# Index counts by one-hot products, token quantising on three engines, and two issuers in the setup of a two-layer gated cross-attention kernel

## Chip, core and metric

The kernel runs on one core of a Trainium2 chip, in one launch. The metric is the device time of that launch in microseconds (us). TensorE (PE) multiplies matrices into PSUM, VectorE (DVE), ScalarE (ACT) and GpSimd (POOL) work on SBUF and PSUM, SyncE (SP) issues most DMA transfers. Each engine runs its own list of instructions in order, and semaphores make one wait for another.

## What is computed

A residual stream x (32 x 56 tokens of 256 values) goes through two layers. Each adds a gated cross-attention on 32 x 1500 context rows and a gated feed-forward part. Layer 0's feed-forward part is the one whose preparation changes:

```python
def _reorder_quantize_x(x, idx):
    scale = jnp.max(jnp.abs(x)) / GLOBAL_DIV
    xr = (x / scale)[:, idx]
    scale_x = jnp.max(jnp.abs(xr), axis=1, keepdims=True) / FP8_MAX
    return _fp8(xr / scale_x), scale_x, scale
def _qlinear(qx, scale_x, scale, W, idx, out_idx=None):
    Wr = W[:, idx]
    w_scale = jnp.max(jnp.abs(Wr), axis=1, keepdims=True) / FP8_MAX
    qw = _fp8(Wr / w_scale)
    y = qx * scale_x @ (qw * w_scale).T * scale
    ...
x = x + tanh(g_xattn[0]) * _L0_xattn_ref(_layernorm(x), ctx_1024, ...)
x = x + tanh(g_ffn[0]) * _L0_ffn_ref(_layernorm(x), w_gate, w_up, w_down, up_reorder_index, down_reorder_index)
x = x + tanh(g_xattn[1]) * _L1_xattn_ref(_layernorm(x), ctx_1024, ...)
x = x + tanh(g_ffn[1]) * _L1_ffn_ref(_layernorm(x), ...)
```

An index list may name a feature several times or never. The kernel therefore counts how often each feature is named (`up_count`, `down_count`), makes a mask of the named ones (`up_mask`, `down_mask`) for the row maxima, and multiplies the weights by the counts.

## The kernel before

Tokens lie as 16 tiles of 112 (two batch rows) by 256. The program is a row of blocks; all engines meet at a block's end, so a block lasts as long as its slowest engine. They are `setup`, `layer0_attention`, `ffn_prepare`, `ffn_run`, `layer1_attention`, `moe_route` and `moe_experts`. The order inside a block is written out by hand, engine by engine.

**setup** (from L441). x is normalised and turned, eight groups of queries are computed, and DVE splits each into `q_hi` and `q_lo` (L587, L589, semaphore `q_read`). SP then copies them by DMA into `q_stack`: 12 issues for half h=0 once `q_read` is 4, then the first context rows (`load_rows`, four issues, after `q_full` 8, since `rows_raw` lies over `normed_t`), then 12 issues for half h=1 once `q_read` is 8. In `layer0_attention`, PE's first work on the rows is L856, and POOL's `diagonal` (L1152) waits for all 24 stacks.

**ffn_prepare** (from L1293). SP loads the index lists and five weight arrays. POOL gathers the gate and up weights by the down indices, 12 indirect DMAs (L1351). DVE counts: the index row is spread over the partitions by PE, compared with each partition's feature number (`equal`, L1490) and added up (L1493); masks come back as rows through `spread_column` (a diagonal on DVE, a product on PE). Then DVE quantises the three weight arrays (L1526 to L1290), spreads their scales, and normalises the tokens (L348 to L368). In `weight_products` PE, ACT and POOL meanwhile multiply layer 1's weights; POOL's part are the splits `qk_lo` and `vo_lo` (L1356, L1358). DVE then multiplies the turned weights by the counts (L1556) and quantises the tokens in four quarters `q` of four tiles, all on DVE: mask (L1564), row maximum (L1566), two small operations, scaling (L1573, four instructions), and `round_fp8`, which has four steps: the exponent bits (L1284), a bound and a product (L1286), an addition (L1288), and the subtraction that writes `qx` (L1290). PE turns each `qx` quarter (L1429) and ACT copies it to `qx_t` (L1465). `ffn_run` starts behind that.

Of the kernel before, what the change touches and what calls it, by code (L numbers as in the profile page):

```python
# [216 lines left out]
def make_persistent(k):  # L217
# [31 lines left out]
    with ExitStack() as s:  # L249
        k.probs = [k.sbuf(s, f"probs{i}", [P, 2, HALF]) for i in range(2)]  # L250
        with ExitStack() as s1:
            k.heads_n = k.sbuf(s1, "heads_n", [P, QT, DC])
            k.heads_hi, k.heads_lo = (k.sbuf(s1, n, [DC, HEADS, 2, SEQ], F16) for n in ("heads_hi", "heads_lo"))
        with ExitStack() as s0:
            k.values_a = k.sbuf(s0, "values_a", [CH0, CHUNKS, HEADS * VW])
            k.rows_raw = k.sbuf(s0, "rows_raw", [CH0, CHUNKS, DC])
# [184 lines left out]
def setup(k):  # L441
# [10 lines left out]

    with nc.Block() as block:
        @block.sync
        def _(sp):
# [17 lines left out]

            for h in range(2):
                if h == 1:
                    sp.wait_ge(q_full, 8)
                    load_rows(k, sp, 0)
                sp.wait_ge(q_read, 4 * (h + 1))
                for p in range(4):
                    for part, src in enumerate((k.q_hi, k.q_hi, k.q_lo)):  # L480
                        sp.dma_start(k.q_stack[32 * part:32 * part + 32, 4 * h + p, :],
                                     src[32 * p:32 * p + 32, h, :]).then_inc(k.q_stacked, 16)
# [149 lines left out]
        def _(a):  # L632
# [7 lines left out]
            for n in range(9):  # L640
# [10 lines left out]
                if n >= 1:  # L651
# [553 lines left out]
IC = 6  # L1205
# [14 lines left out]
def ffn_memory(k, s):  # L1220
    sb = lambda name, shape, dt=F32: k.sbuf(s, name, shape, dt)
    k.up_row_i = sb("up_row_i", [1, D], I32)
    k.down_row_i = sb("down_row_i", [1, INNER], I32)
    k.up_row = sb("up_row", [1, D])
    k.down_row = sb("down_row", [1, INNER])
    k.down_col = sb("down_col", [P, IC], I32)
    k.ones = sb("ones", [P, P])
    k.feature_i = sb("feature_i", [P, IC], I32)
    k.feature = sb("feature", [P, IC])
# [19 lines left out]
    with ExitStack() as prep:  # L1249
# [4 lines left out]
        k.equal = k.sbuf(prep, "equal", [P, INNER])  # L1254
        k.idx_b = k.sbuf(prep, "idx_b", [P, INNER])
# [37 lines left out]
def ffn_prepare(k):  # L1293
# [9 lines left out]
    (ld, gathered, consts, own_p, casts, counted, spread, wq_done, turned, turned_read, tok_read,  # L1303
     x_done, scales, ld_w) = k.sems(*("f0_" + n for n in (
         "ld", "gathered", "consts", "own_p", "casts", "counted", "spread", "wq_done",
         "turned", "turned_read", "tok_read", "x_done", "scales", "ld_w")))
    (ld1, w_turned, w_copied, w_full, w_read, qk_copied, qk_split) = k.sems(*("w1_" + n for n in (
        "ld", "turned", "copied", "full", "read", "qk_copied", "qk_split")))

# [11 lines left out]
    with nc.Block() as block:  # L1321
        @block.sync
        def _(sp):
            one = lambda v: v.rearrange("(o d) -> o d", o=1)
            up, down = i["L0_ffn_up_reorder_index"], i["L0_ffn_down_reorder_index"]
            sp.dma_start(k.down_col[:, 0:IC - 1], down[0:5 * P].rearrange("(c p) -> p c", p=P),
                         allow_slow_non_contiguous=True).then_inc(ld, 16)
            sp.dma_start(k.down_col[0:ITAIL, IC - 1:IC], down[5 * P:INNER].rearrange("(p o) -> p o", o=1)
                         ).then_inc(ld, 16)
            sp.dma_start(k.up_row_i[:, :], one(up)).then_inc(ld, 16)  # L1330
            sp.dma_start(k.down_row_i[:, :], one(down)).then_inc(ld, 16)
            sp.dma_start(k.wd[:, :, :], i["L0_ffn_w_down"].rearrange("(c p) n -> p c n", p=P)
                         ).then_inc(ld_w, 16)
# [6 lines left out]
        def _(g):  # L1340
            g.memset(k.ones[:, :], 1.0).then_inc(consts, 1)
            g.iota(k.feature_i[:, :], [[P, IC]], base=0, channel_multiplier=1).then_inc(consts, 1)
            for w in (k.wg, k.wu):
                g.memset(w[:, IC - 1, :], 1.0).then_inc(own_p, 1)
            g.memset(k.qd[:, :, INNER:IPAD], 0.0).then_inc(consts, 1)
            g.wait_ge(ld, 64)
            g.wait_ge(own_p, 2)
            for w, name in ((k.wg, "L0_ffn_w_gate"), (k.wu, "L0_ffn_w_up")):
                for c in range(IC):
                    n = chunk(c)  # L1350
                    g.indirect_dma_start(w[0:n, c, :], None, i[name], bass.IndirectOffsetOnAxis(  # L1351
                        ap=k.down_col[0:n, c:c + 1], axis=0)).then_inc(gathered, 16)
# [7 lines left out]
            g.wait_ge(qk_split, 2 * HEADS)  # L1360

        def weight_products(pe):

            pe.wait_ge(ld1, 64)
            for h in range(HEADS + 1):
                if h < HEADS:
                    if h >= 2:
                        pe.wait_ge(w_copied, h - 1)
                    else:
                        pe.wait_ge(scales, 1)  # L1370
# [19 lines left out]
        def _(pe):  # L1390

            pe.wait_ge(casts, 3)
            pe.matmul(k.bank(0, (0, P), D), k.ones_row[:, :], k.up_row[:, :], start=True, stop=True)
            for h in range(2):
                last = pe.matmul(k.bank(1 + h, (0, P), IHALF), k.ones_row[:, :],
                                 k.down_row[:, h * IHALF:(h + 1) * IHALF], start=True, stop=True)
            last.then_inc(spread, 1)

            pe.wait_ge(consts, 3)
            n = 0  # L1400
            for _name, count, _dst in spreads(k):
                if _name == "gate_scale":
                    weight_products(pe)
# [19 lines left out]
            for q in range(NT // 4):  # L1423
                pe.wait_ge(x_done, q + 1)
                for c in range(DK):
                    pe.wait_ge(turned_read, 2 * DK + IC)
                    at_least(pe, tok_read, n - (2 * DK + IC) - 1)
# [7 lines left out]
        def _(a):  # L1435
# [24 lines left out]
            norm.scalar(a)  # L1460
            n = 2 * DK + IC
            for q in range(NT // 4):
                for c in range(DK):
                    a.wait_ge(turned, n + 1)
                    a.activation(k.qx_t[:, c, q * 4 * TT:(q + 1) * 4 * TT], turn_bank(k, n)[:, 0:4 * TT],  # L1465
                                 ACT.Identity).then_inc(tok_read, 1)
# [3 lines left out]
        def _(v):  # L1470
            chain = Chain(v, k)
            v.wait_ge(ld, 64)
            v.wait_ge(consts, 3)
            v.tensor_copy(k.up_row[:, :], k.up_row_i[:, :]).then_inc(casts, 1)
            v.tensor_copy(k.down_row[:, :], k.down_row_i[:, :]).then_inc(casts, 1)
            v.tensor_copy(k.feature[:, :], k.feature_i[:, :]).then_inc(casts, 1)
            v.wait_ge(casts, 3)
            v.wait_ge(spread, 1)

            for size, pieces, count in ((D, DK, k.up_count), (INNER, IC, k.down_count)):  # L1480
                if size == D:
                    src = k.bank(0, (0, P), D)
                    chain.mark(v.tensor_copy(k.idx_b[:, 0:D], src))
                else:
                    for h in range(2):
                        chain.mark(v.tensor_copy(k.idx_b[:, h * IHALF:(h + 1) * IHALF],
                                                 k.bank(1 + h, (0, P), IHALF)))
                chain.settle()
                for c in range(pieces):
                    chain.mark(v.tensor_scalar(k.equal[:, 0:size], k.idx_b[:, 0:size],  # L1490
                                               k.feature[:, c:c + 1], None, ALU.is_equal))
                    chain.settle()
                    chain.mark(v.tensor_reduce(count[:, c:c + 1], k.equal[:, 0:size], AX.X, ALU.add))  # L1493
                    chain.settle()
            n = 0

            def spread_column(name, column, pieces, dst, rows):

                nonlocal n
                for c in range(pieces):  # L1500
                    if n >= 2:
                        v.wait_ge(counted, n - 1)
# [3 lines left out]
                v.wait_ge(counted, n)  # L1506
# [4 lines left out]
            spread_column("up_count", k.up_count, DK, k.up_mask, P)  # L1511
            chain.mark(v.tensor_scalar(k.up_mask[:, :], k.up_mask[:, :], 1.0, None, ALU.min))
            chain.settle()
            spread_column("down_count", k.down_count, IC, k.down_mask, P)
            chain.mark(v.tensor_scalar(k.down_mask[:, :], k.down_mask[:, :], 1.0, None, ALU.min))
            chain.settle()
# [1287 lines left out]
```

## Time and profile before

| what | us |
|---|---|
| median of three runs | 3266.1 (3265.81 to 3267.85) |
| the profiled execution | 3267.14 |
| its span in the profile | 3265.4 |

| busy share of the span | PE | DVE | ACT | POOL |
|---|---|---|---|---|
| whole program | 88% | 72% | 65% | 39% |

The shares are means over stages with different limits. `setup` fills the first 73.6 us of the span; `ffn_prepare` lies from 1433 to 1568 us, and there PE is idle for most of the time. A timeline row reads: start in us, duration in us (from the first start to the last end where it merges several), engine, source line, operation, output and inputs, count, and in brackets the idle time ahead of it and what ended it. SPq stands for issues of SP's DMA queue.

### The profile page before, as it was taken

To read this page: it belongs to the slowest core of one execution; us is meant where nothing else is said; L and a number is where in the kernel's file an instruction comes from. 1 tells how busy PE (TensorE), PEld (TensorE's weight loads), DVE (VectorE), ACT (ScalarE), POOL (GpSimd) and SP (SyncE) were. 2 spreads that over 40 slices of the span, in tenths; PEclk is the share of its full clock that TensorE was granted. 3 is DMA by queue.
4 is the path that set the end of the run, shared out by engine and by line. 5 is a ranking of instruction groups with operands and counts; after the bars stand their busy time and mean duration, and the time that the engine had idled before them with its cause. 6 is when DMAs were issued, how large, how long until landed. Compare 5 with 4: busy or idle time off the path is not lost. (4 is left out here: it accounts for less than half of the span.)

```text
span 3265.4 us, 88342 instructions
## 1 busy us (share of the span) xinstructions
PE 2867.9 (88%) x34652; PEld 2067.8 (63%) x34652; DVE 2355.4 (72%) x3424; ACT 2119.1 (65%) x2820; POOL 1264.3 (39%) x720
## 2 busy tenths in 40 slices
PE   4899999999999999964449899999999999999839
PEld 2466666666666666643234677777777777777729
DVE  4566666666666666658876788888878888888646
ACT  3677777777777777732334676666666666667626
POOL 2222222222222222223430555555555555555522
PEclk8899999999999999976669999999999999999969
DMA  4333333332333333230013211111111111111054
GB/s 103 76 77 80 77 78 79 77 80 72 79 79 79 79 79 79 70 107 0 0 32 147 104 51 51 51 51 52 51 52 45 50 51 52 51 52 47 1 179 140
DMA packets 137840, 225.51 MB, mean 69 GB/s; under 512 B 22323, under 2 KB 98645, under 8 KB 136153
## 3 DMA queue, kind: packets, MB, share of 16 engines
q1 hardware_dynamic: 134905, 214.79, 23.3%
q8 instruction: 285, 4.67, 0.6%
q0 software_dynamic: 2528, 5.05, 0.5%
q14 instruction: 122, 1.00, 0.1%
HBM read 117.78 MB, written 22.27 MB: 43 GB/s over the span
## 5 line engine op out<-in xcount | busy, mean ns | idle before, releaser
L2301 POOL TENSOR_TENSOR probs_lo<-probs,probs_hi 125x896 f16<-125x896 f32 x384 | 735.3, 1915 | 659.4 <-ACT probs_hi L2120 659.4
L2114 ACT ACTIVATE probs<-shifted,mask_bias 125x896 f32<-125x896 f32 x384 | 400.2, 1042 | 404.5 <-DVE shifted L2161 380.2
L1062 DVE TENSOR_REDUCE maxima<-psum 112x1 f32<-112x496 f32 (+1 forms) x1024 | 509.7, 544 | 170.7 <-PE psum L841 167.5
L2225 DVE CUSTOM_DVE_ANT_0 masked<-psum,bias_row 128x1500 bf16<-128x1500 f32 x224 | 385.3, 1720 | 169.8 <-PE psum L1969 161.5
L1169 POOL TENSOR_TENSOR kc<-kc,krs 128x1536 f32<-128x1536 f32 x64 | 220.3, 3442 | 738.0 <-ACT krs L999 738.0
L2016 PE MATMUL psum<-rows_hi,probs_hi 125*128 125x129 f16 x2688 | 478.3, 221 | 19.3 <-DVE rows_all L2169 8.4
L2020 PE MATMUL psum<-rows_hi,probs_lo 125*128 125x129 f16 x2688 | 477.1, 221 | 0.0
L2018 PE MATMUL psum<-rows_lo,probs_hi 125*128 125x128 f16 x2688 | 476.3, 220 | 0.0
L2161 DVE TENSOR_TENSOR shifted<-psum,shift 125x896 f32<-125x896 f32 x384 | 417.3, 1087 | 47.2 <-PE psum L2001 46.4
L1015 ACT ACTIVATE probs<-psum 124x896 f32<-124x896 f32 x384 | 354.9, 924 | 135.5 <-PE psum L827 135.4
L2120 ACT ACTIVATE probs_hi<-shifted,mask_bias 125x896 f16<-125x896 f32 x384 | 394.3, 1027 | 0.0
L2001 PE MATMUL psum<-q_hi,ctx_hi 128*125 128x448 f16 x768 | 277.1, 361 | 37.4 <-DVE shifted L2161 27.7
L841 PE MATMUL psum<-key_hi,q_block 128*112 128x496 f16 (+1 forms) x768 | 280.1, 401 | 30.0 <-DVE maxima L1062 27.7
L2016 PEld LDWEIGHTS psum<-rows_hi,probs_hi 125*128 125x128 f16 x2688 | 263.0, 98 | 61.5 <-issue 23.0
L827 PEld LDWEIGHTS psum<-q_diag,key_stack 128*124 128x124 f16 (+1 forms) x3328 | 241.5, 133 | 65.1 <-issue 28.8
L2018 PEld LDWEIGHTS psum<-rows_lo,probs_hi 125*128 125x128 f16 x2688 | 264.1, 98 | 23.2 <-issue 0.2
L2001 PE MATMUL psum<-q_hi,ctx_lo 128*125 128x448 f16 x768 | 271.5, 354 | 0.0
L2001 PE MATMUL psum<-q_lo,ctx_hi 128*125 128x448 f16 x768 | 271.5, 354 | 0.0
L2020 PEld LDWEIGHTS psum<-rows_hi,probs_lo 125*128 125x128 f16 x2688 | 263.0, 98 | 0.0
L827 PE MATMUL psum<-q_diag,key_stack 128*124 128x112 f16 (+1 forms) x3328 | 254.3, 220 | 8.4 <-ACT probs L1015 4.4
L865 PE MATMUL psum<-ctx_t,wk 128*128 128x496 f32 x384 | 201.1, 608 | 14.6 <-ACT ksq L978 14.6
L876 PE MATMUL psum<-wv,ctx_t 128*124 128x256 f32 x768 | 205.2, 390 | 0.3 <-ACT values_a L986 0.3
(399 smaller groups left out, 5664.9 us busy)
## 6 DMA issues: line engine op xcount, KB each, us to landing
key_stack<-key_hi SPq DMA_DIRECT2D x512, 96.0 KB
key_stack<-key_lo SPq DMA_DIRECT2D x256, 96.0 KB
rows<-in_ctx_dram SPq DMA_DIRECT2D x32, 750.0 KB
bias_row<-bias_scratch SPq DMA_DIRECT2D x32, 750.0 KB, 4.1
rows_raw<-in_ctx_dram SPq DMA_DIRECT2D x96, 248.0 KB
w<-in_L_ffn_w_dram SPq DMA_DIRECT2D x16, 1024.0 KB, 10.1
q_hi_scratch<-q_stage_hi SPq DMA_DIRECT2D x4, 1792.0 KB, 5.7
q_lo_scratch<-q_stage_lo SPq DMA_DIRECT2D x4, 1792.0 KB, 10.1
```

Source lines behind the costliest of these rows:

```text
L827: last = pe.matmul(dst[:, (m % 4) * TT:(m % 4 + 1) * TT], k.key_stack[odd][:, m, b, cols], k.q_diag[odd][:, m, :, :], start=True, stop=True)
L1015: a.activation(k.probs[j % 2][0:CH0, :, :], scores_bank((0, CH0)), ACT.Exp, scale=SCALE0 / (UP * UP)).then_inc(exp_done, 1)
L1062: last = v.tensor_reduce(k.maxima[:, m, c:c + 1], k.bank(maxima_bank(m, b), (0, TT), hi - lo, lo), AX.X, ALU.max)
L2001: last = pe.matmul(dst, ctx, q[odd][:, h * HALF:(h + 1) * HALF], start=(n == 0), stop=(n == 2))
L2016: pe.matmul(dst[:, t // 3, at:at + DC + 1], p_hi, rows_hi, start=(j == 0 and t % 3 == 0), stop=False, skip_group_check=True)
L2018: pe.matmul(dst[:, t // 3, at:at + DC], p_hi, rows_lo, start=False, stop=False, skip_group_check=True)
L2020: last = pe.matmul(dst[:, t // 3, at:at + DC + 1], p_lo, rows_hi, start=False, stop=(j == CHUNKS - 1), skip_group_check=True)
L2114: a.activation(k.probs[j % 2][0:CH1, :, :].rearrange("p h c -> p (h c)"), src, ACT.Exp, bias=bias, scale=SCALE1 / (UP * UP)).then_inc(p_do ...
L2120: a.activation(k.probs_hi[j % 3][:, :], src, ACT.Exp, bias=bias, scale=SCALE1 / (UP * UP)).then_inc(hi_done, 1)
L2161: v.tensor_tensor(k.shifted[j % 2][:, :, :], k.banks(S, 2, (0, CH1), HALF), k.shift1[odd][0:CH1, :].rearrange("p (h c) -> p h c", h=2), AL ...
L2225: v.tensor_tensor_reduce(k.masked[:, :, :], shared(3, (0, P), SPAN1), k.bias_row[:, :, :], 1.0, -3e38, ALU.add, ALU.max, k.max_f[:, m:m + ...
L2301: g.tensor_tensor(k.probs_lo[j % 3][:, :], k.probs[j % 2][0:CH1, :, :].rearrange("p h c -> p (h c)"), k.probs_hi[j % 3][:, :], ALU.subtrac ...
```

## The change

1. **Setup.** `rows_raw` and `values_a` change places in memory, so `rows_raw` lies over `normed` and no longer over `normed_t`. SP loads the first rows as soon as the turned tokens are copied (`norm.wait_all`), ahead of all stacks. Of the h=1 stacks SP issues quarters 0 and 1 and ACT quarters 2 and 3 (6 issues each).
2. **Index counts.** The index lists are loaded as columns only. DVE makes one-hot rows in bf16 (`equal[p, j] = (index p == j)`), two buffers; PE multiplies them by ones and adds up in PSUM, which gives the counts as rows on all partitions. The masks are one `min` each from PSUM, and eight small products turn row 0 of the counts into columns. `weight_products` follows at once on PE. DVE and PE now wait for all five weight loads (`ld1` 80), where DVE waited for `wd` alone.
3. **Token quantising.** The mask product and the subtraction that writes `qx` go to POOL, the scaling by `inv_x` to ACT (`scale_rows`), the rest stays on DVE, which finds the next quarter's scales ahead of the three steps of this one.

```diff
-            k.values_a = k.sbuf(s0, "values_a", [CH0, CHUNKS, HEADS * VW])
             k.rows_raw = k.sbuf(s0, "rows_raw", [CH0, CHUNKS, DC])
+            k.values_a = k.sbuf(s0, "values_a", [CH0, CHUNKS, HEADS * VW])
...
+            norm.wait_all(sp)
+            load_rows(k, sp, 0)
             for h in range(2):
-                if h == 1:
-                    sp.wait_ge(q_full, 8)
-                    load_rows(k, sp, 0)
                 sp.wait_ge(q_read, 4 * (h + 1))
-                for p in range(4):
...
+                stack_queries(sp, h, range(4) if h == 0 else range(2))
...
+            a.wait_ge(q_read, 8)
+            stack_queries(a, 1, range(2, 4))
...
+            for size, pieces, count_banks in ((D, DK, (3,)), (INNER, IC, (4, 5))):
...
+                        last = pe.matmul(k.bank(bank, (0, P), wide), k.ones_bf[0:rows, :],
+                                         k.equal[0:rows, n % 2, h * wide:(h + 1) * wide],
+                                         start=(c == 0), stop=(c == pieces - 1))
...
+            weight_products(pe)
...
+                    v.tensor_scalar(k.equal[0:rows, n % 2, 0:size], k.feature[0:rows, 0:size],
+                                    k.index_col[0:rows, at + c:at + c + 1], None, ALU.is_equal).then_inc(casts, 1)
...
             v.wait_ge(gathered, 16 * 2 * IC)
-            v.wait_ge(ld_w, 16)
+            v.wait_ge(ld1, 80)
...
+            chain.mark(v.tensor_copy(k.up_count[:, :], k.bank(6, (0, P), DK)))
+            chain.mark(v.tensor_copy(k.down_count[:, :], k.bank(6, (0, P), IC, DK)))
...
+                g.tensor_tensor(k.xm[:, ts, :], k.normed[:, ts, :], mb, ALU.mult).then_inc(x_masked, 1)
...
+                g.tensor_tensor(k.qx[:, ts, :], k.xs[:, ts, :], k.xm[:, ts, :], ALU.subtract).then_inc(x_done, 1)
```

SP's queue at the end of `setup`, before (names are output and input of a DMA):

```order
L481 DMA q_stack<-q_hi 32x1792 x2
L481 DMA q_stack<-q_lo 32x1792
L434 DMA rows_raw<-in_ctx_dram 124x4x128 [waits q_full]
L434 DMA rows_raw<-in_ctx_dram 124x4x128 x2
L437 DMA rows_d<-in_ctx_dram 16x128
L481 DMA q_stack<-q_hi 32x1792 [waits q_read]
```

The same queue now, from the row loads to the block's end:

```order
L434 DMA rows_raw<-in_ctx_dram 124x4x128 [waits copied_v,copied_a]
L434 DMA rows_raw<-in_ctx_dram 124x4x128 x2
L437 DMA rows_d<-in_ctx_dram 16x128
L457 DMA q_stack<-q_hi 32x1792 [waits q_read]
...
L457 DMA q_stack<-q_hi 32x1792 [waits q_read]
L457 DMA q_stack<-q_hi 32x1792
L457 DMA q_stack<-q_lo 32x1792
L457 DMA q_stack<-q_hi 32x1792 x2
L457 DMA q_stack<-q_lo 32x1792
L460 UNCONDITIONAL_BRANCH [waits tails]
```

The row loads moved ahead of the first stack; behind the second wait for `q_read` stand 6 issues where 12 stood. ACT's list ends with the other six.

DVE in one quarter of the token quantising, before:

```order
L1564 TENSOR_TENSOR xm<-normed,up_mask 112x1024
L1566 TENSOR_REDUCE amax_x<-xm 112x4 [waits vec]
L1569 RECIPROCAL inv_x<-amax_x 112x4 [waits vec]
L1570 TENSOR_SCALAR scale_x<-amax_x 112x4
L1573 TENSOR_SCALAR xs<-normed,inv_x 112x256 [waits vec]
L1573 TENSOR_SCALAR xs<-normed,inv_x 112x256 x3
L1284 TENSOR_SCALAR xm<-xs 112x1024 [waits vec]
L1286 TENSOR_SCALAR xm<-xm 112x1024 [waits vec]
L1288 TENSOR_TENSOR xs<-xs,xm 112x1024 [waits vec]
L1290 TENSOR_TENSOR qx<-xs,xm 112x1024 [waits vec]
```

DVE now, the third quarter's scales and the second quarter's three steps:

```order
L1600 TENSOR_REDUCE amax_x<-xm 112x4 [waits f0_x_masked]
L1603 RECIPROCAL inv_x<-amax_x 112x4 [waits vec]
L1604 TENSOR_SCALAR scale_x<-amax_x 112x4
L1606 TENSOR_SCALAR inv_x<-inv_x 112x4 [waits vec]
L1615 TENSOR_SCALAR xm<-xs 112x1024 [waits f0_x_scaled]
L1617 TENSOR_SCALAR xm<-xm 112x1024 [waits vec]
L1619 TENSOR_TENSOR xs<-xs,xm 112x1024 [waits vec]
```

POOL at the end of its list in `ffn_prepare` now, where before nothing stood behind the splits:

```order
L1365 TENSOR_TENSOR vo_lo<-product_up,vo_hi 128x256
L1372 TENSOR_TENSOR xm<-normed,up_mask 112x1024 [waits norm_tile,w1_qk_split]
L1372 TENSOR_TENSOR xm<-normed,up_mask 112x1024 [waits norm_tile] x3
L1376 TENSOR_TENSOR qx<-xs,xm 112x1024 [waits f0_x_magic] x4
L1326 UNCONDITIONAL_BRANCH
```

The two 112x1024 products of each quarter left DVE for POOL, and the four scalings for ACT.

## Rows read from the trace of the kernel before

**Rows 1.** Timeline of SP's queue, end of setup.

```profile
57.06 5.28 SPq L434 DMA_DIRECT2D rows_raw<-in_ctx_dram  x3
...
65.50 1.15 SPq L481 DMA_DIRECT2D q_stack<-q_hi  x2
...
72.41 0.60 SPq L481 DMA_DIRECT2D q_stack<-q_lo  x1
```

**Rows 2.** Timeline of ACT, DVE and POOL in setup and at its end.

```profile
31.75 0.54 ACT L302 ACTIVATE normed_t<-psum 128x448 f32<-128x448 f32 x1 [0.95 <-PE psum L293]
...
60.07 0.63 DVE L589 TENSOR_TENSOR q_lo<-q_all,q_hi 128x448 f16<-128x448 f32 x1
...
73.66 0.16 POOL L1136 MEMSET kc<- 128x64 f32 x1 [58.12 <-POOLq L453]
```

**Rows 3.** Another issuer's DMA in the timeline; a stack's landing among the DMA issues.

```profile
7.08 0.78 POOL L518 DMA_DIRECT2D bias_in<-in_L_xattn_bq_dram  x1
...
q_stack<-q_hi SPq DMA_DIRECT2D x16, 112.0 KB, 2.5
```

**Rows 4.** ffn_prepare: timeline, one gather's landing, one window (ending: clock, DMA share, GB/s).

```profile
1436.06 0.28 DVE L1474 CAST up_row<-up_row_i 1x256 f32<-1x256 int32 x1 [3.54 <-DMA down_row_i<-_down_reorder_index_dram]
...
1461.02 1.76 DVE L1526 TENSOR_TENSOR wtmp<-wg,up_mask 128x1536 f32<-128x1536 f32 x1
...
1451.67 1.20 POOL L1351 DMA_INDIRECT wu<-in_L_ffn_w_up_dram,down_col  x1 [0.30 <-issue]
...
wu<-in_L_ffn_w_up_dram,down_col POOLq DMA_INDIRECT x1, 5.5
...
1456.50:1457.00 0.50, 0.50 (x3) 0.26 (x2) 0.28 (x1) 0.00 (x0) 0.00 (x0) 0.50 0.00 0
```

**Rows 5.** Timeline of DVE and ACT, normalising and the first and last token quarters.

```profile
1524.01 5.26 DVE L368 TENSOR_SCALAR normed<-rows_all,moments,rstd 112x256 f32<-112x256 f32 x16
...
1534.76 1.22 DVE L1564 TENSOR_TENSOR xm<-normed,up_mask 112x1024 f32<-112x1024 f32 x1
...
1558.17 1.22 DVE L1564 TENSOR_TENSOR xm<-normed,up_mask 112x1024 f32<-112x1024 f32 x1
1559.42 1.22 DVE L1566 TENSOR_REDUCE amax_x<-xm 112x4 f32<-112x1024 f32 x1
...
1560.95 1.14 DVE L1573 TENSOR_SCALAR xs<-normed,inv_x 112x256 f32<-112x256 f32 x4
1562.12 0.69 DVE L1284 TENSOR_SCALAR xm<-xs 112x1024 uint32<-112x1024 uint32 x1
...
1564.84 1.22 DVE L1290 TENSOR_TENSOR qx<-xs,xm 112x1024 bf16<-112x1024 f32 x1
...
1566.71 0.98 ACT L1465 ACTIVATE qx_t<-psum 128x448 bf16<-128x448 bf16 x2 [6.83 <-PE psum L1429]
```

**Rows 6.** Groups by line in ffn_run: a POOL product of two 112x704 operands, mean ns.

```profile
L1756 POOL TENSOR_TENSOR hidden<-gate,hidden x16 | 26.9, 1678 | 10.6 <-ACT gate L1727 5.6 <-DVE hidden L1668 5.1
```

**Rows 7.** Timeline of ffn_run: the same DVE operations without and beside POOL.

```profile
1617.19 8.09 POOL L1764 TENSOR_TENSOR q_hidden<-hidden,gate 112x704 bf16 x4 [11.53 <-DVE hidden L1695]
...
1610.50 1.62 DVE L1690 TENSOR_SCALAR gate<-hidden 112x2816 uint32<-112x2816 uint32 x1
...
1616.82 3.08 DVE L1677 TENSOR_REDUCE amax_t<-hidden 112x4 f32<-112x2816 f32 x1
...
1620.03 0.49 DVE L1681 TENSOR_SCALAR scale_t<-amax_t 112x4 f32<-112x4 f32 x1
...
1620.63 3.13 DVE L1690 TENSOR_SCALAR gate<-hidden 112x2816 uint32<-112x2816 uint32 x1
```

**Rows 8.** Timeline at the start of layer1_attention: normalising beside a POOL operation.

```profile
1694.95 1.35 POOL L2293 TENSOR_SCALAR mask_bias<-mask_bias 125x384 f32<-125x384 f32 x1
...
1695.14 5.50 DVE L368 TENSOR_SCALAR normed<-rows_all,moments,rstd 112x256 f32<-112x256 f32 x16
```

**Rows 9.** Timeline of POOL's splits in ffn_prepare, one of 32.

```profile
1471.31 2.18 POOL L1356 TENSOR_TENSOR qk_lo<-product_up,qk_hi 128x256 f16<-128x256 f32 x1
```

More of the change, by code:

```diff
@@ L451, in setup, with stack_queries @@
     GROUP = 4 * TT
+    def stack_queries(eng, h, quarters):
+        for p in quarters:
+            for part, src in enumerate((k.q_hi, k.q_hi, k.q_lo)):
+                eng.dma_start(k.q_stack[32 * part:32 * part + 32, 4 * h + p, :],
+                              src[32 * p:32 * p + 32, h, :]).then_inc(k.q_stacked, 16)
     with nc.Block() as block:
@@ L1360, in _ @@
             g.wait_ge(qk_split, 2 * HEADS)
+            for q in range(NT // 4):
+                ts = slice(4 * q, 4 * q + 4)
+                norm.wait_tiles(g, 4 * q + 4)
+                mb = k.up_mask[0:TT, :].unsqueeze(1).to_broadcast([TT, 4, D])
+                g.tensor_tensor(k.xm[:, ts, :], k.normed[:, ts, :], mb, ALU.mult).then_inc(x_masked, 1)
+            for q in range(NT // 4):
+                ts = slice(4 * q, 4 * q + 4)
+                g.wait_ge(x_magic, q + 1)
+                g.tensor_tensor(k.qx[:, ts, :], k.xs[:, ts, :], k.xm[:, ts, :], ALU.subtract).then_inc(x_done, 1)
         def weight_products(pe):
-            pe.wait_ge(ld1, 64)
+            pe.wait_ge(ld1, 80)
             for h in range(HEADS + 1):
@@ L1390, in _ @@
         def _(pe):
[L1392 to L1399, printed above, removed]
+            pe.wait_ge(consts, 8)
+            n = 0
+            for size, pieces, count_banks in ((D, DK, (3,)), (INNER, IC, (4, 5))):
+                wide = size // len(count_banks)
+                for c in range(pieces):
+                    rows = P if size == D else chunk(c)
+                    pe.wait_ge(casts, 3 + n + 1)
+                    for h, bank in enumerate(count_banks):
+                        last = pe.matmul(k.bank(bank, (0, P), wide), k.ones_bf[0:rows, :],
+                                         k.equal[0:rows, n % 2, h * wide:(h + 1) * wide],
+                                         start=(c == 0), stop=(c == pieces - 1))
+                    last.then_inc(counted, 1)
+                    n += 1
+            pe.wait_ge(casts, 3 + n + 2)
+            for c in range(DK):
+                pe.matmul(k.bank(6, (0, P), 1, c), k.count_row[:, c * P:(c + 1) * P], k.ones[0:1, 0:1],
+                          start=True, stop=True)
+            for c in range(IC):
+                last = pe.matmul(k.bank(6, (0, P), 1, DK + c),
+                                 k.count_row[:, D + c * P:D + (c + 1) * P], k.ones[0:1, 0:1],
+                                 start=True, stop=True)
+            last.then_inc(counted, 1)
+            weight_products(pe)
             n = 0
             for _name, count, _dst in spreads(k):
-                if _name == "gate_scale":
-                    weight_products(pe)
                 for c in range(count):
@@ L1460, in _, with scale_rows @@
             norm.scalar(a)
+            def scale_rows(q):
+                a.wait_ge(x_scale, q + 1)
+                for t in range(4 * q, 4 * q + 4):
+                    a.activation(k.xs[:, t, :], k.normed[:, t, :], ACT.Identity,
+                                 scale=k.inv_x[:, t:t + 1]).then_inc(x_scaled, 1)
             n = 2 * DK + IC
+            scale_rows(0)
             for q in range(NT // 4):
+                if q + 1 < NT // 4:
+                    scale_rows(q + 1)
                 for c in range(DK):
@@ L1477, in _ @@
+            v.tensor_copy(k.index_col[0:ITAIL, DK + IC - 1:], k.down_col[0:ITAIL, DK + IC - 1:]).then_inc(casts, 1)
             v.wait_ge(casts, 3)
[L1478 to L1488, printed above, removed]
-                for c in range(pieces):
[L1490 to L1494, printed above, removed]
+            n = 0
@@ L1495, in _ @@
+            chain.settle()
             n = 0
```

119 lines of the change are left out of this document (64 added, 55 removed).

## Prediction

> **What bounds the kernel now.** The mean busy shares decide nothing here: both edited stages are short ones in which PE mostly waits. So I read stage by stage: first each engine's timeline where a block ends, to see who is released last there, then what DVE does in ffn_prepare and when the DMA engines go quiet.
>
> In setup the last computing engine is DVE: its last `q_lo` ends at 60.07 + 0.63 = 60.70 us [rows 2]. SP is the late one. Its row loads take the queue from 57.06 to 65.50, the twelve h=1 stacks follow, one every 0.63 ((72.41 - 65.50) / 11), and the last issue ends at 73.01 [rows 1]. POOL's first work of the next block starts 0.65 later [rows 2]. So setup ends with SP's issues; the stacks' landing, 2.5 after an issue [rows 3], is not waited for there.
>
> In ffn_prepare DVE is the path from the index lists to the last `qx`. It gets its first list at 1436.06 and counts until 1461.02, when it begins to quantise weights. What that needs besides the masks would be there earlier: the DMA engines are at 0.00 from 1456.5, and the last gather, issued at 1451.67, lands 5.5 later, at 1457.2 [rows 4]. At the end the four token quarters start at 1534.76 and every 7.80 ((1558.17 - 1534.76) / 3); the last subtraction ends at 1566.06 and ACT's last copy at 1567.69 [rows 5].
>
> **Part 1, setup.** The row loads wait for the turned tokens' copies, which end at 32.3 [rows 2], and occupy SP for 8.4 (57.06 to 65.50), so until 41. The h=0 stacks before them ended at 57.06 and so began at 57.06 - 12 x 0.63 = 49.5; the loads are done by then and cost nothing. The h=0 issues end at 57 as before. SP then waits for `q_read` 8 at 60.70, and 6 issues end at 60.70 + 6 x 0.63 = 64.5. ACT, whose own work is done, issues its 6 in the same time if an issue costs it what it costs SP. No row shows an ACT issue; the nearest are SP's (0.60 for one [rows 1]) and POOL's (0.78, [rows 3]), so ACT ends between 64.3 and 65.4. I take SP's price: the last issue ends at 64.5 where it was 73.01, 8.5 less, and I count 8.4 for the new issuer. Lower bound: 12 issues one by one, 60.70 + 7.6 = 68.3, saves 4.7. Behind ACT's six issues only the block's end is queued. The prologue follows at its old distance: the rows have landed long before PE asks for them, and POOL's `diagonal`, the only reader of the stacks, stands behind seven memsets and `blocks`, with its result needed only by the scores behind the whole prologue.
>
> **Part 2, the counts.** The old path on DVE goes. What is left is 15 operations on at most 704 columns; 1024 columns of the dearest kind cost 1.22 [rows 5], so it is under 18 long (by columns, about 10), and lies between 1436 and 1454 beside the weight loads. If that cover were gone it would cost those 10. So DVE begins at the later of two landings: the gather's 1457.2, which moves a little if POOL's bigger iota holds the first gather, and the five loads of `ld1`, which belong to the same busy stretch of the DMA engines. I take 1457.3 where 1461.02 stood, 3.7 less. The bytes are the same, so I see no much earlier end; bounds 1456.5 and 1458.5. Behind DVE's new wait for all five loads only weight work is queued. PE's `weight_products` wait for the same loads and were behind the old counting; they, and POOL's splits, move forward by about as much. Then DVE has two more copies of at most six columns; a small operation takes 0.15 ((1560.95 - 1559.42 - 1.22) / 2 [rows 5]), so 0.3 together. Sum: 3.4 less, bounds 2.3 and 4.5.
>
> **Part 3, the tokens.** Let time run from the first normalising instruction (1524.01 before). Before, the chain is: 5.26 normalising, the turned weights until 10.75, four quarters of 7.80 until 42.05, and 1.63 for the last turn and copies: 43.7 [rows 5].
>
> Now, per quarter, DVE keeps the maximum (1.22) and three small operations, 1.7 together, and three steps, 2.7 (1562.12 to 1564.84) [rows 5]. POOL's product of two 112x1024 operands isn't in the trace; 704 columns take 1.68 [rows 6], which by columns gives 2.44; I take 2.5. ACT's scalings of 256 columns cost at most the copies' 0.49 each [rows 5], 2.0 for four.
>
> POOL does not run beside DVE freely, and the trace shows which operations collide. Beside four POOL products in a row the exponent step on 2816 columns takes 3.13 where it takes 1.62 alone, a four-column operation takes 0.49, and the four POOL products take 8.09 where four times 1.68 is 6.7: they wait for each other. The maximum over 2816 columns takes 3.08 beside them, less than 1.22 for 1024 gives by columns (3.36) [rows 5, 7]. Normalising, with a POOL operation that reaches 1.16 into it, takes 5.50 where it takes 5.26 alone [rows 5, 8]; it is hardly held. The Trainium skill, "SBUF — State Buffer", section "Who interferes with whom", says that DVE and POOL share one pair of ports as an exclusive lock, held for a whole instruction, that reductions never take it, and that products of two SBUF operands and fast single-source operations do. The rows above bear that out for the exponent step and the maximum; whether normalising is such an operation is a rival below.
>
> The chain then: masks run on POOL from 1.4, four times 2.5, until 11.4, under normalising and the turned weights. DVE finds the first scales from 11.0 and the second until 14.4; its three steps end at 17.1 and POOL subtracts until 19.6. DVE meanwhile has the next maximum until 18.3; then its small operations are held until 19.6 and end at 19.9, the three steps at 22.6, POOL's subtraction at 25.1. So a turn is 5.5 long: 2.7 steps, 2.5 subtraction, 0.3 small operations. The third subtraction ends at 30.6. The fourth quarter has no scales left to find: steps until 33.3, subtraction until 35.8, 1.6 for turn and copies, 37.4. ACT's scaling of the third quarter stands behind its copies of the first: 19.6 + 1.6 + 2.0 = 23.2, needed at 19.9 + 5.5 = 25.4; the fourth's ends at 28.7, needed at 30.6. Gain 43.7 - 37.4 = 6.3. Bounds: nothing (rival b), and 9, if POOL and DVE cost each other nothing and DVE's 4.4 per quarter sets the pace (12.7 + 4 x 4.4 + 2.5 + 1.6 = 34.4).
>
> **Sum.** 8.4 + 3.4 + 6.3 = 18.1. The profiled execution took 3267.14 (span 3265.4 and 1.7 around it, which stays), so 3249.0; the median of the runs lies 1.0 below it, so I predict 3248.
>
> **Rivals.** (a) ACT is no second stream: the issues go out one by one and setup ends at 68.3. Gain 4.7 there, 14.4 in all, time 3252. For it: no row shows two such issuers at once. Against: POOL is a second issuer early in setup, and an issue costs it 0.78 at most [rows 3]. Chance 0.12.
>
> (b) POOL's masks hold normalising. By the skill's section above they would, if normalising is a fast single-source operation. As a mechanism here: four tiles take 1.3, then a mask takes 2.5 in which DVE gets little done, and only then come the next four tiles. Three of the four masks so cost 2.1 each, 6.3, and eat part 3. Time 3266.1 - 11.8 = 3254. Against: in [rows 8] the first tile alone would then have waited for 1.16. Chance 0.13.
>
> (c) POOL's operations stretch beside DVE, and the kernel gets slower. By its 256 columns a split should take 0.61; beside DVE's long products one took 2.18 [rows 9], 3.6 times as much. All four masks stand ahead of the first subtraction on POOL, so with P for one of these operations the subtractions begin at 1.4 + 4P, and the end comes at 1.4 + 4P + 4P + 3 x 3.0 (steps and small operations between them) + 1.6 = 8P + 12. With P = 2.44 x 3.6 = 8.8 that is 82, 38 later than before, and the kernel takes 3266.1 - 11.8 + 38 = 3292. It decides from 8P + 12 = 43.7 + 11.8, P = 5.4. Against: four products beside DVE took 2.0 each for 704 columns [rows 7], so 2.9 here. Chance 0.04.
>
> (d) (a) and (b) together, with the loads landing late: 4.7 + 2.3 + 0 = 7.0, time 3259; the change then does little of what it says. Chance 0.06.
>
> (e) The waits between POOL and DVE are cheap and part 3 gains 9. Time 3245. Chance 0.07.
>
> **How the numbers follow.** My forecast, 3246 to 3251, has 0.58. The range takes in (a), (b) and (e) and leaves out (c), (d) and the outermost bounds: 3243.5 to 3256. A measurement of this kernel can tell about 0.2%, 6.5 us, from no change. Faster by more than that, below 3259.6: the forecast, (a), (b), (e) and part of (d), 0.92. Within: the rest of (d) and a mild (c), 0.05. Slower: 0.03.
>
> **What would show it.** After the change: POOL's first memset of `layer0_attention` near 65 (69 for (a)); DVE's first weight product near 1457.3 - 8.4, released by a DMA; the 16 normalising instructions in 5.3 to 5.8 (near 11 for (b)); POOL's masks 2.5 each and its subtractions up to 3.5 (8 or more for (c)); DVE's exponent step right behind a subtraction in the second to fourth quarter; 37.4 from the first normalising instruction to ACT's last copy. What would make me wrong above all: loads that land much earlier or later than 1457, ACT's issues dearer than POOL's, or DVE waiting for ACT's scalings.

## Result and profile after

The changed kernel takes 3251.75 us (3250.65 to 3253.83) where the kernel before takes 3266.1 in the same comparison: ratio 0.9955, 95% interval [0.9944, 0.9965]. That is 14.35 less; the forecast was 3248.0, 18.1 less. The time lies inside the range, but one of the three terms is wrong. The stages of the two profiled executions, cut at POOL's first memset of each block:

| stage | before | after | gained |
|---|---|---|---|
| `setup` | 73.66 | 67.72 | 5.94 |
| `layer0_attention` | 1359.35 | 1357.85 | 1.50 |
| `ffn_prepare` | 134.94 | 130.09 | 4.85 |
| `ffn_run` | 106.17 | 105.19 | 0.98 |
| the rest | 1591.28 | 1589.15 | 2.13 |

The sum is the spans' difference, 15.4. Only two of the stages were edited. In the twelve other profiles below, `layer0_attention` takes 1357.7 to 1359.0 and the rest 1586.3 to 1591.2 without any edit there: executions differ by about as much as those two rows gain. But the kernel before, of which there is one profile, lies above both ranges, so whether the 4.6 of the three unedited stages are chance is not shown.

Setup, timelines of SP, ACT (ACTq is its DMA queue), DVE and POOL; they answer to [rows 1, 2]:

```profile
32.75 4.92 SPq L434 DMA_DIRECT2D rows_raw<-in_ctx_dram  x3
...
62.38 0.63 DVE L592 TENSOR_TENSOR q_lo<-q_all,q_hi 128x448 f16<-128x448 f32 x1
...
66.13 0.60 SPq L457 DMA_DIRECT2D q_stack<-q_lo  x1
...
63.04 1.43 ACTq L457 DMA_DIRECT2D q_stack<-q_hi  x2
...
66.44 0.62 ACTq L457 DMA_DIRECT2D q_stack<-q_lo  x1
...
67.72 0.16 POOL L1141 MEMSET kc<- 128x64 f32 x1 [52.15 <-POOLq L460]
```

Both queues issue at once from the last `q_lo` on. From its end to the memset it is 67.72 - 63.01 = 4.71, where [rows 2] gives 73.66 - 60.70 = 12.96: 8.25 less. But that last `q_lo` itself ends 2.3 later than before, and so the stage shows 5.94.

ffn_prepare, timelines of DVE, POOL and ACT; they answer to [rows 4, 5]:

```profile
1451.10 1.76 DVE L1558 TENSOR_TENSOR wtmp<-wg,up_mask 128x1536 f32<-128x1536 f32 x1 [14.32 <-DMA wo<-in_L_xattn_Wo_dram]
...
1512.96 11.33 DVE L368 TENSOR_SCALAR normed<-rows_all,moments,rstd 112x256 f32<-112x256 f32 x16
...
1514.48 2.38 POOL L1372 TENSOR_TENSOR xm<-normed,up_mask 112x1024 f32<-112x1024 f32 x1 [19.80 <-DVE normed L368]
1517.74 2.44 POOL L1372 TENSOR_TENSOR xm<-normed,up_mask 112x1024 f32<-112x1024 f32 x1 [0.87 <-DVE normed L368]
...
1529.79 1.21 DVE L1600 TENSOR_REDUCE amax_x<-xm 112x4 f32<-112x1024 f32 x1
...
1536.00 2.34 POOL L1376 TENSOR_TENSOR qx<-xs,xm 112x1024 bf16<-112x1024 f32 x1 [9.29 <-DVE xs L1619]
1541.24 2.34 POOL L1376 TENSOR_TENSOR qx<-xs,xm 112x1024 bf16<-112x1024 f32 x1 [2.89 <-DVE xs L1619]
...
1537.09 0.18 DVE L1603 RECIPROCAL inv_x<-amax_x 112x4 f32<-112x4 f32 x1
1537.18 1.19 DVE L1604 TENSOR_SCALAR scale_x<-amax_x 112x4 f32<-112x4 f32 x1
...
1546.82 2.53 DVE L1615 TENSOR_SCALAR xm<-xs 112x1024 uint32<-112x1024 uint32 x1 [0.43 <-ACT xs L1491]
...
1554.41 0.98 ACT L1501 ACTIVATE qx_t<-psum 128x448 bf16<-128x448 bf16 x2 [3.98 <-PE psum L1455]
```

DVE counts under the loads and then stands idle for 14.32. The 16 normalising instructions take 11.33 and not 5.26: each mask (2.4) starts when four tiles are ready, and the next one only 0.87 after it has ended. The subtractions then follow each other every 5.24. While one runs, a product on four columns (`scale_x`, 0.14 elsewhere in this stretch) takes 1.19 and ends with it; the reciprocal just ahead, also from SBUF to SBUF, takes its usual 0.18. From the first normalising instruction to ACT's last copy it is 42.4; before it was 43.7. Two more lines, from the DMA issues of this block (KB, us from issue to landing), first before, then after:

```profile
wo<-in_L_xattn_Wo_dram SPq DMA_DIRECT2D x1, 2048.0 KB, 19.9
...
wo<-in_L_xattn_Wo_dram SPq DMA_DIRECT2D x1, 2048.0 KB, 21.5
```

This load is issued 3.9 after the block's start now and was issued 4.0 after it before, and it is the last to land. The group of line L368 in this stretch gives the single durations (min/median/max in ns):

```profile
L368 DVE TENSOR_SCALAR normed<-rows_all,moments,rstd x16: 397/404/2434, 1513.0 to 1523.9; 112x256 f32<-112x256 f32 x16
```

The longest is as long as a mask.

### The profile page after: what moved, and what is told of

Same layout as the page of the kernel before. It is cut to its first block and busy times, and to the rows that moved or that the text cites. A ratio compares the mean times of both kernels' runs of the same rounds, so it can differ in the third digit from the quotient of the medians.

```text
span 3250.0 us, 88342 instructions
## 1 busy us (share of the span) xinstructions
PE 2869.8 (88%) x34660; PEld 2067.2 (64%) x34660; DVE 2343.4 (72%) x3387; ACT 2126.3 (65%) x2836; POOL 1286.1 (40%) x731
```

## Experiments

The runs were timed in four groups, each with the kernel before beside it, whose median was 3265.0 to 3267.5 there. A difference of 2 or 3 us between runs of different groups therefore rests on the traces.

**a1: part 1 undone.**

```diff
-            norm.wait_all(sp)
-            load_rows(k, sp, 0)
             for h in range(2):
+                if h == 1:
+                    sp.wait_ge(q_full, 8)
+                    load_rows(k, sp, 0)
                 sp.wait_ge(q_read, 4 * (h + 1))
-                stack_queries(sp, h, range(4) if h == 0 else range(2))
+                stack_queries(sp, h, range(4))
...
-            a.wait_ge(q_read, 8)
-            stack_queries(a, 1, range(2, 4))
```

> The changed kernel (3251.75) with part 1 alone undone: SP loads the rows between the two halves of the stacks again and issues all 24 stacks itself. Theory T1, read from the two traces: part 1 is worth 5.9 (POOL's first memset of layer0_attention 73.66 before, 67.72 after), because the early row loads start while PE's first Q products run and make them late (eight of them took 5.25 instead of 3.24, and everything behind stands 2.3 later); then this run takes 3257.7, the eight products take 3.2 again and the first stack is issued at 49.5. Rival T2: the late products are chance, part 1 is worth the forecast 8.4: 3260.2, and the products may take 3.2 or 5.2 here.

Measured: 3259.62, ratio to the kernel before 0.9978 [0.9969, 0.9987]; 7.9 more than the changed kernel. PE's groups from 32 to 39 us and POOL's timeline:

```profile
L623 PE MATMUL psum<-normed_t,wq 128*128 128x448 f32 x9 | 6.4, 865 | 0.8 <-ACT normed_t L302 0.8
```

```profile
75.94 0.16 POOL L1140 MEMSET kc<- 128x64 f32 x1 [60.41 <-POOLq L460]
```

The first Q products are slow here too (865 ns), though no row load runs beside them, and in a4 below, with the early loads, they take 545 ns. T1 falls: the early loads do not make them slow. The changed kernel's profile has slow products as well, and against it the memset comes 75.94 - 67.72 = 8.22 later, so part 1 is worth about 8, as T2 says. That the slow products are chance, as T2 also says, is not shown (last section).

**b3: SP issues all 24 stacks, the rows stay early.**

```diff
-                stack_queries(sp, h, range(4) if h == 0 else range(2))
+                stack_queries(sp, h, range(4))
...
-            a.wait_ge(q_read, 8)
-            stack_queries(a, 1, range(2, 4))
```

> The changed kernel with all 24 stacks issued by SP again; the rows stay loaded early. Theory T1: an issue costs 0.62 to 0.67 on either queue and the two queues run side by side, so that six more issues on SP cost 3.8: 3255.6, POOL's first memset of layer0_attention 3.7 later against the last q_lo than with two issuers. Rival T2, as in the forecast's rival (a): two queues share one path for issues, the second issuer gives nothing, and the run stays at 3251.7.

Measured: 3256.07, ratio 0.9966 [0.9954, 0.9979]; 4.3 more. Timelines of DVE, SP and POOL:

```profile
61.10 0.63 DVE L592 TENSOR_TENSOR q_lo<-q_all,q_hi 128x448 f16<-128x448 f32 x1
...
68.68 0.59 SPq L457 DMA_DIRECT2D q_stack<-q_lo  x1
...
69.92 0.16 POOL L1139 MEMSET kc<- 128x64 f32 x1 [54.38 <-POOLq L460]
```

69.92 - 61.73 = 8.19. T1: of the 8.25 the early rows bring 4.8 and the second issuer 3.5.

**b2: part 2 alone**, the edit of a1 and that of a2 together.

> The changed kernel with parts 1 and 3 undone: of the change only the counts by products on PE (part 2) and the loads that belong to them. Theory T1, the forecast's size: part 2 gains 3.4 (bounds 2.3 and 4.5), the run stands 3.4 below the kernel before. Rival T2, by what parts 1 and 3 leave of the whole (14.4 less 7.9 less 1.6): 4.9. In the profile, for T2: DVE's first weight product about 2.5 earlier than before after the block's start (28.0 to 25.5), and another 1.5 to 2 gained in the quantising of the weights behind it, since POOL's splits start later against DVE.

Measured: 3260.56, ratio 0.9982 [0.9973, 0.9992], so 2.6 to 8.8 below the kernel before, which both sizes fit. The trace is finer:

```profile
1460.03 1.76 DVE L1539 TENSOR_TENSOR wtmp<-wg,up_mask 128x1536 f32<-128x1536 f32 x1 [14.53 <-DMA wo<-in_L_xattn_Wo_dram]
...
1512.96 5.32 DVE L348 BATCH_NORM_STATS2 bn<-rows_all 112x6 f32<-112x256 f32 x16
```

The block starts at 1434.46, so weight quantising begins 25.57 after it (28.01 before) and the statistics 52.93 after that (54.83 before): 2.44 and 1.90, and the whole block is 4.30 shorter. The second piece was not in the forecast, and its size changes with the rest of the kernel: in the changed kernel the statistics start at 1504.79, 53.69 after the first weight product, so that only 1.14 is gained there. Part 2 then gives 2.5 + 1.1 = 3.6 in the changed kernel. That the second piece comes from POOL's splits standing otherwise against DVE was not tried by itself.

**b4: DVE waits for the gathers and `w_down` alone**, PE for the other four loads.

```diff
-                         ).then_inc(ld1, 16)
+                         ).then_inc(ld_w, 16)
...
-            pe.wait_ge(ld1, 80)
+            pe.wait_ge(ld1, 64)
...
-            v.wait_ge(ld1, 80)
+            v.wait_ge(ld_w, 16)
```

> The changed kernel, with DVE waiting for the gathers and w_down alone and not for the other four weight loads (wo lands last, at 1451.0 in the trace). Theory T1: the gathers, last issued at about 1443.5 and 6.0 to 7.0 under way, land at 1449.5 to 1450.5, so that DVE's first weight product moves by 0.5 to 1.5 and the run takes 1 less, 3250.7. Rival T2 (wo's load is what holds DVE, and the gathers are there much earlier): 4 or more, 3247.5.

Measured: 3250.89, ratio 0.9949 [0.9935, 0.9963].

```profile
1449.81 1.76 DVE L1558 TENSOR_TENSOR wtmp<-wg,up_mask 128x1536 f32<-128x1536 f32 x1 [12.64 <-issue]
```

That is 23.83 after the block's start, 1.7 earlier. So `wo` does land last and costs DVE 1.7, a little over T1. The last gather, issued at 1443.9 and 5.9 to 6.3 under way, lands close to 1449.8, where DVE begins; T2 falls.

**a2: part 3 undone**, all token work back on DVE as in the code before.

```diff
-                g.tensor_tensor(k.xm[:, ts, :], k.normed[:, ts, :], mb, ALU.mult).then_inc(x_masked, 1)
...
-                g.tensor_tensor(k.qx[:, ts, :], k.xs[:, ts, :], k.xm[:, ts, :], ALU.subtract).then_inc(x_done, 1)
...
-                    a.activation(k.xs[:, t, :], k.normed[:, t, :], ACT.Identity,
-                                 scale=k.inv_x[:, t:t + 1]).then_inc(x_scaled, 1)
...
+                chain.mark(v.tensor_tensor(k.xm[:, ts, :], k.normed[:, ts, :], mb, ALU.mult))
...
+                    chain.mark(v.tensor_scalar(k.xs[:, t, :], k.normed[:, t, :], k.inv_x[:, t:t + 1], FP8_MAX,
+                                               ALU.mult, ALU.mult))
...
+                round_fp8(v, chain, k.xs[:, ts, :], k.xm[:, ts, :], k.qx[:, ts, :]).then_inc(x_done, 1)
```

> The changed kernel with part 3 alone undone: masks, scalings and all of the rounding back on DVE in the old order. Theory T1 (POOL's masks hold normalising, so that part 3 gains 7.3 in the quarters and loses 6.07 in normalising): the 16 normalising instructions take 5.26 again, the stretch from the first of them to ACT's last copy takes 43.7 instead of 42.4, and the run takes 1.3 more than the changed kernel, 3253.0. Rival T2 (the forecast's 6.3 is gained and something else between the blocks took it): 3258.

Measured: 3253.32, ratio 0.9954 [0.9941, 0.9968]; 1.6 more than the changed kernel. Timelines of DVE and ACT:

```profile
1512.96 5.25 DVE L368 TENSOR_SCALAR normed<-rows_all,moments,rstd 112x256 f32<-112x256 f32 x16
...
1555.68 0.98 ACT L1483 ACTIVATE qx_t<-psum 128x448 bf16<-128x448 bf16 x2 [6.83 <-PE psum L1446]
```

Normalising starts at the same instant as after, and the last copy comes 1.27 later. T1 holds: part 3 is worth 1.3, not 6.3.

**a3: the masks wait for all 16 tiles.**

```diff
-                norm.wait_tiles(g, 4 * q + 4)
+                norm.wait_tiles(g, NT)
```

> The changed kernel, with all four POOL masks waiting for the last of the 16 normalised tiles instead of each for its own four. Theory T1 (a POOL product of two operands holds DVE's normalising for its whole length, and nothing else is lost): normalising takes 5.3 instead of 11.33, the masks run under the turned weights (5.5 of DVE work that reads PSUM), the first scales are found when the turned weights end, and the run takes 6.0 less than the changed kernel, 3245.7. Rival T2 (a mask costs DVE about 2 wherever it stands): the turned weights or the first scales stretch by as much, and the run stays at 3251.7.

Measured: 3248.95, ratio 0.9944 [0.993, 0.9958]; 2.8 less than the changed kernel, and `ffn_prepare` 126.36 long, 3.7 less. Timelines of DVE and POOL:

```profile
1511.39 5.26 DVE L368 TENSOR_SCALAR normed<-rows_all,moments,rstd 112x256 f32<-112x256 f32 x16
...
1516.79 9.25 POOL L1372 TENSOR_TENSOR xm<-normed,up_mask 112x1024 f32<-112x1024 f32 x4 [23.67 <-DVE normed L368]
...
1523.81 2.26 DVE L1606 TENSOR_SCALAR inv_x<-inv_x 112x4 f32<-112x4 f32 x1
```

With the masks gone from beside it, normalising takes 5.26: that they held it is shown. The turned weights, read from PSUM, took their usual 5.5 beside them. But the masks run until 1526.04, and a DVE operation on four columns (0.17 elsewhere) took 2.26 and ended with the last of them. From the first normalising instruction to ACT's last copy it is 38.6, 3.8 less than after: 6.07 came back and about 2.2 were lost again, T1 with a price that it had left out.

**a4: masks with one operand**, the product with the mask replaced by one with 1.0, so that the tokens are not masked.

```diff
-                g.tensor_tensor(k.xm[:, ts, :], k.normed[:, ts, :], mb, ALU.mult).then_inc(x_masked, 1)
+                g.tensor_scalar(k.xm[:, ts, :], k.normed[:, ts, :], 1.0, None, ALU.mult).then_inc(x_masked, 1)
```

> The changed kernel, with each POOL mask replaced by a product of the same 112x1024 elements with the constant 1.0, at the same places and under the same waits: one operand from SBUF instead of two. The mask is left out of the tokens. Theory T1 (the second operand makes POOL's operation hold normalising; the trace before showed only an operation with one operand beside it, 5.50 instead of 5.26): normalising takes 5.3 to 6.3, and the run 5 to 6 less than the changed kernel, 3246. Rival T2 (any POOL operation holds it, the one of the trace before simply reached too little into it): normalising takes about 5.3 plus three times the length of the new operation, up to 11.3, and the run 3251.

Measured: 3251.13, ratio 0.9951 [0.9937, 0.9965]; normalising took 8.96. The groups of the two lines (min/median/max in ns):

```profile
L368 DVE TENSOR_SCALAR normed<-rows_all,moments,rstd x16: 400/406/1187, 1511.5 to 1520.1; 112x256 f32<-112x256 f32 x16
...
L1371 POOL TENSOR_SCALAR xm<-normed x4: 2765/2788/2801, 1513.1 to 1521.4; 112x1024 f32<-112x1024 f32 x4
```

Neither theory: an operation with one operand holds normalising too, but by at most about 0.8 in one piece (1187 less the usual 400), not for its 2.79. Over the 7.4 in which POOL and normalising run together it costs 3.7, half of it. The two-operand mask stopped normalising for its whole length (2434 beside 2.4 us). Operation and number of operands change together here, so which of them counts is not told apart.

**c2: the closing subtraction back on DVE.**

```diff
-                v.tensor_tensor(value, value, magic, ALU.add).then_inc(x_magic, 1)
+                chain.mark(v.tensor_tensor(value, value, magic, ALU.add))
+                chain.settle()
+                v.tensor_tensor(k.qx[:, ts, :], value, magic, ALU.subtract).then_inc(x_done, 1)
```

> The changed kernel with one step of part 3 undone: the subtraction that ends the rounding is back on DVE, the masks stay on POOL and the scalings on ACT. Theory T1 (POOL's subtraction of 2.34 holds DVE's small operations and its exponent step until it ends, so that the move to POOL saves DVE nothing): a quarter takes 1.6 for its scale and 3.9 for four steps, 5.5 instead of 5.23, and the last one ends 1.1 sooner; from the first maximum to ACT's last copy 23.7 to 25.6 instead of 25.60, time 3250 to 3252. Rival T2, as the forecast had it (the subtraction is work taken off DVE): 1.22 more per quarter, less 0.3, so 3.7 more in all, 3255.

Measured: 3251.41, ratio 0.9954 [0.994, 0.9967]; `ffn_prepare` 128.44 long, 1.65 less than after. Timelines of DVE and ACT:

```profile
1529.72 1.21 DVE L1596 TENSOR_REDUCE amax_x<-xm 112x4 f32<-112x1024 f32 x1
...
1552.50 0.98 ACT L1497 ACTIVATE qx_t<-psum 128x448 bf16<-128x448 bf16 x2 [2.87 <-PE psum L1451]
```

23.76 from first maximum to the end of the last copy, where the changed kernel takes 25.60. So this move costs 1.8: T1, read from the trace, as the time hardly differs from the changed kernel's. The turns between the maxima are longer here (5.72 and 5.44 for 4.46 and 5.24); the gain, 3.3, lies behind the fourth maximum, where in the changed kernel the exponent step was held to 2.53 and POOL's last subtraction took 2.34. What part 3 gains in the quarters must then come from the masks and the scalings.

**b1: statistics and normalising in DVE's wait.** `norm.vector` moves ahead of the wait for the gathers, `norm.scalar` ahead of ACT's copies.

```diff
+            norm.vector(v, chain)
+            norm.wait_tiles(v, NT)
             v.wait_ge(gathered, 16 * 2 * IC)
...
-            norm.vector(v, chain)
-            norm.wait_tiles(v, NT)
```

> The changed kernel, with the statistics and the normalising of the tokens moved from behind the spread scales to ahead of DVE's wait for the weights (where DVE now stands idle for 14.3), and ACT's two small steps for them ahead of its copies; POOL's masks stay behind its splits and so run while DVE spreads the scales. Theory T1: the 13.4 of statistics and normalising (5.3 + 1.2 + 0.2 + 0.8 + 0.8 + 5.3) fit into the idle 14.3, and 19.5 go from the path (1504.79 to 1524.33), less what the masks, four times 2.4, hold of the scale spreading's operations on SBUF: between 0 and 9. Time 3232 to 3241, 3236 taken. Rival T2: normalising in that place holds POOL's issues of the gathers, they land up to 5 later, and that comes on top: 3241 or more. In the profile: DVE's first weight product at about 25.5 after the block's start for T1, at 28 or more for T2.

Measured: 3237.52, ratio 0.9912 [0.9898, 0.9926]; 14.2 less than the changed kernel. Timelines of DVE and POOL:

```profile
1444.47 5.26 DVE L368 TENSOR_SCALAR normed<-rows_all,moments,rstd 112x256 f32<-112x256 f32 x16
1450.63 1.76 DVE L1560 TENSOR_TENSOR wtmp<-wg,up_mask 128x1536 f32<-128x1536 f32 x1 [0.91 <-DMA wo<-in_L_xattn_Wo_dram]
...
1496.19 7.64 DVE L1541 TENSOR_SCALAR diag<-ident,amax_w 128x128 f32<-128x128 f32 x5
...
1494.30 9.25 POOL L1372 TENSOR_TENSOR xm<-normed,up_mask 112x1024 f32<-112x1024 f32 x4
```

The idle 14.32 shrinks to 0.91 and the weight product still begins 25.5 after the block's start (1425.15): T1. The masks now hold the scale spreading.

**c1: b1, and the masks behind the last spread scale.**

```diff
-                norm.wait_tiles(g, 4 * q + 4)
+                g.wait_ge(counted, COUNTS + 2 * IC + DK)
```

> As the kernel with statistics and normalising in DVE's wait for the weights, but POOL's four masks start when the last scale has been spread and not beside it. In the profile of that kernel the masks ran from 1494.30 to 1503.55 and held the products with the unit matrix (five of them took 7.64), so that the way from the gate scales' copy to the up scales took 11.46 instead of 5.90. Theory T1 (a mask costs DVE only where DVE works from SBUF to SBUF; reading PSUM, as the turned weights do, is free): 5.6 come back, and 2.2 are lost at the first scales, whose small operation waits for the fourth mask; 3.4 less than 3237.5, 3234. Rival T2 (four masks cost DVE the same wherever they run): no less than 3237.5.

Measured: 3234.67, ratio 0.9904 [0.9889, 0.9919]. The block takes 112.40 against b1's 116.07. Timelines of DVE and POOL:

```profile
1505.06 2.14 DVE L1584 TENSOR_SCALAR down_scale<-down_scale,gates 112x256 f32<-112x256 f32 x1
...
1504.71 9.30 POOL L1372 TENSOR_TENSOR xm<-normed,up_mask 112x1024 f32<-112x1024 f32 x4 [9.49 <-PE psum L1433]
```

T1, with the loss in another place: one operation on SBUF (0.35 after) stands behind the first mask, 1.8.

**d1: c1 with c2's subtraction**, beside **d2: the changed kernel again.**

> The three findings together: statistics and normalising in DVE's wait for the weights, POOL's masks behind the last spread scale, the closing subtraction back on DVE. Theory T1 (the gains are in different stretches and add up): 1.8 less than the kernel with the first two, which took 3234.7, so 3232.9, and about 18.9 less than the changed kernel in the same call. Rival T2 (they overlap: DVE's subtraction now stands where the masks' tail or ACT's scalings end last): 3234.7.

> The changed kernel, unedited, beside the one above and for its setup. Theory T1 (the late start of the first Q products is chance, as it appeared with the old setup too): the first stack is issued somewhere from 49.5 to 51.9, the way from the last q_lo's end to POOL's first memset of layer0_attention is 4.7 as in the first profile, time 3251.7. Rival T2 (the early row loads cause it): the first stack at 51.5 to 51.9 again.

Measured: d1 3235.52, ratio 0.9902 [0.9887, 0.9917]; d2 3252.86, ratio 0.9957 [0.9943, 0.9971]. d1 is 17.3 below the changed kernel on the same chip. Its `ffn_prepare` takes 111.06, 1.34 less than c1's, which is nearer T1's 1.8 than T2's nothing; but its time can't be told from c1's, so the last step is seen in the block alone. d2's first stack is issued at 51.69, which fits both of its theories; a1 and a4 have shown that the early loads are not the cause. Its way from `q_lo` to the memset is 4.70.

## Why the prediction came out as it did

**Part 1, 8.4: right.** On its own stretch it measured 8.25, and undoing it cost 7.9. The issues took what was taken for them (SP about 0.62, ACT about 0.67), rival (a) did not come, and the early loads cost nothing there. Judged by the stage's end, 5.94, and by the memset, at 67.72 instead of near 65, the term would have looked missed: in that profile the last `q_lo` came 2.3 late, behind slow first products on PE that a1 shows without part 1 too.

**Part 2, 3.4: 3.6 measured, but by two misses that cancel.** All counting was covered, as argued. The weights began 2.5 earlier instead of 3.7: DVE's last release was to come at 1457.3, 24.3 after the block's start, and came at 25.5, because `wo` took 21.5 to land where it had taken 19.9 (why, no run shows); without the wait for it DVE began 1.7 earlier (b4). Quantising behind it got 1.1 shorter, which had no term. POOL's splits were to move forward by about as much as DVE; they did not: the first starts 30.7 after the block's start, where it was 30.9. So that the size fits is partly luck.

**Part 3, 6.3: wrong.** The failed step is "normalising [...] is hardly held". Rival (b), given 0.13, came with its mechanism and its price: 6.3 stood there for the hold, 6.07 was measured (11.33 instead of 5.26). The error lay in reading [rows 8]: that POOL operation has one operand and reached only 1.16 into normalising, and the mask has two. a4 shows that the form of the POOL operation counts, and a3 that the masks alone did it. The Trainium skill, "SBUF — State Buffer", section "Who interferes with whom", says that the engine that comes first has the shared pair for the whole instruction and the other is fully blocked. The two-operand masks agree (2434 ns for one normalising instruction); the one-operand operation in a4 does not (1187 ns beside 2788), and there the measurement decides. The rest of the part was sized well: a turn of 5.24 where 5.5 was taken, ACT's scalings in time but for up to 0.43. But the subtraction's move, which had no price of its own in the prediction, costs 1.8 (c2). The prediction's own numbers would have shown a loss: with the subtraction on DVE a turn is 1.7 + 2.7 + 1.22 = 5.6 where it took 5.5, and the last one ends 2.5 - 1.22 = 1.3 sooner.

**Sum.** In the changed kernel's profile the parts give 8.25 + 3.6 + 1.3 = 13.1. Less the 2.3 by which the last `q_lo` came late, these are the 10.8 of the two edited stages; the other 4.6 of the spans' difference stand in stages without an edit. So the 14.35 are not accounted for to the last microsecond. Of the 18.1 forecast, part 3 fell short by 5.0, and the two others came within 0.2. The forecast's 3248.0 missed the result by 3.75, rival (b)'s 3254 by 2.25 on the other side. The result lies outside the forecast's own 3246 to 3251 and inside the wider range, which was made to take in (a) and (b). Rival (a)'s number, 3252, comes nearest, and that is chance: both queues did issue at once, and the second one brought 3.5 (b3).

## What to carry to other kernels

Work moved from VectorE to GpSimd is not free there: here a two-operand product on SBUF stopped VectorE's scalar products and exponent steps from SBUF to SBUF until its end, so it belongs beside maxima (1.21 beside it), PSUM reads or idle time. Before making a step cheaper under a load's cover, look what else could stand there: the 14.3 that the new counting left idle were worth more (14.2, b1) than any part of the change. And judge a term on the stretch from its own release to its own end, not by where a stage ends.

## What the runs showed that was not expected

PE's first Q products of setup, at a granted clock of 1.00, the upper of its two levels, take 545 ns on average in some executions (a4) and 865 in others (a1, both from 32 to 39 us). From the first of the 32 products to the last it is 19.1 in the profile before and in a4, and 20.7 to 21.8 in the other twelve, up to 2.6 more. Part 1 does not decide it (a1, a4), nor does part 3 (a2); b2, with part 2 alone, has it too. But the kernel before has one profile only, so it is open whether the slow products came with the edits or by chance, and their cause is open as well. Stacks issued by ACT land later than SP's, as the DMA issues of the changed kernel show (median us to landing at the end):

```profile
q_stack<-q_hi SPq DMA_DIRECT2D x12, 112.0 KB, 2.2
...
q_stack<-q_hi ACTq DMA_DIRECT2D x4, 112.0 KB, 3.8
```

POOL's `diagonal` waits 0.77 for the last of them. `layer0_attention` is not longer for it: 1357.85 here, and 1358.36 in b3, where ACT issues none.
